# Reordering the head of a quantised graph block: weight statistics, constants, fillers and the early tiles of x

## The diff under test

VectorE computes the reciprocals of the scalars ahead of the weight statistics and then takes the four statistics in a row; the other constants (`cst`) are made by ScalarE, in eight activations ahead of the weight's centring. VectorE zeroes `xq` first of all, and TensorE's twelve first fillers read `xq` in place of the identity and `two_i`. The statistics of x's second, third and fourth tile change places: the second's come behind the weight's variance, the third's behind the weight's quantisation with its aggregate behind the first support's quantisation, the fourth's behind that. x's second tile is quantised before the fourth tile's statistics.

```diff
 # ScalarE
             act.dma_start(par[:], scalars).then_inc(par_loaded, 16)
+            act.wait_ge(cst_done, 1)
+            nc.scalar.activation(cst[:, 4:5], rec[:, 1:2], ACT.Copy, scale=WGT_LEVELS).then_inc(cst_done, 1)
...
+            act.wait_ge(cst_done, 8)
+            nc.scalar.activation(cst[:, 3:4], cst[:, 5:6], ACT.Copy, scale=1.0 / ACT_LEVELS).then_inc(cst_done, 1)
             act.wait_ge(wgt_mean, 1)
 # VectorE
+            nc.vector.memset(xq[:], 0.0).then_inc(filler_ready, 1)
+            dve.wait_ge(par_loaded, 16)
+            nc.vector.reciprocal(rec[:], par[:]).then_inc(cst_done, 1)
             for i in range(KC):
                 dve.wait_ge(wgt_loaded[i], 16)
                 nc.vector.bn_stats(wst[:, i, :], wgt[:, i, :]).then_inc(wgt_stat, 1)
-                if i == 0:
-                    dve.wait_ge(par_loaded, 16)
-                    nc.vector.reciprocal(rec[:], par[:]).then_inc(cst_done, 1)
...
-                if i == 2:
-                    nc.vector.tensor_scalar(cst[:, 4:5], rec[:, 1:2], WGT_LEVELS, None, ALU.mult).then_inc(cst_done, 1)
...
             nc.vector.tensor_copy(wmv[:, 2:3], bank[:, 1, 0:1]).then_inc(wgt_mean, 1)
-            moments_x(0, 1)
             dve.wait_ge(wgt_avg, 3)
             nc.vector.tensor_scalar(wmv[:, 5:6], bank[:, 2, 0:1], -D * D / (D * D - 1.0), None,
                                     ALU.mult).then_inc(wgt_stat, 1)
+            moments_x(0, 1)
             aggregate_x(0, 1)
-            moments_x(0, 2)
             dve.wait_ge(wgt_rstd, 1)
...
-            aggregate_x(0, 2)
             dve.wait_ge(wgt_scaled, 1)
...
-            nc.vector.tensor_scalar(cst[:, 3:4], cst[:, 5:6], 1.0 / ACT_LEVELS, None, ALU.mult).then_inc(cst_done, 1)
-            stats_x(0, 3)
+            moments_x(0, 2)
             quantise_x(0, 1)
             quantise_support(0, 0)
+            aggregate_x(0, 2)
+            moments_x(0, 3)
             split_lo(0, 0, 0)
+            aggregate_x(0, 3)
             quantise_x(0, 2)
             quantise_support(0, 1)
             stats_x(1, 0)
 # TensorE
-            pe.wait_ge(ident_ready, 2)
-            keep_busy(12)
-
+            pe.wait_ge(filler_ready, 1)
+            for _ in range(12):
+                nc.tensor.matmul(bank[:, 5, :], xq[:, 0, 0:P], xq[:, 1, :], start=True, stop=True)
             pe.wait_ge(ones_ready, 1)
             pe.wait_ge(ident_ready, 3)
             pe.wait_ge(wgt_stat, KC + 1)
```

More of the change, by code:

```diff
@@ L143, in quantised_gnn_block @@
         par_loaded, stored, stored_last = sem("par_loaded"), sem("stored"), sem("stored_last")
-        ident_zero, ident_ready, ones_ready, columns_ready, cst_done = (
-            sem(s) for s in ("ident_zero", "ident_ready", "ones_ready", "columns_ready", "cst_done"))
+        ident_zero, ident_ready, ones_ready, columns_ready, cst_done, filler_ready = (
+            sem(s) for s in ("ident_zero", "ident_ready", "ones_ready", "columns_ready", "cst_done", "filler_ready"))
         wgt_stat, wgt_avg, wgt_rstd, wgt_mean = sem("wgt_stat"), sem("wgt_avg"), sem("wgt_rstd"), sem("wgt_mean")
@@ L676, in _ @@
             act.dma_start(par[:], scalars).then_inc(par_loaded, 16)
+            act.wait_ge(cst_done, 1)
+            nc.scalar.activation(cst[:, 4:5], rec[:, 1:2], ACT.Copy, scale=WGT_LEVELS).then_inc(cst_done, 1)
+            nc.scalar.activation(cst[:, 0:1], rec[:, 2:3], ACT.Copy, scale=ACT_LEVELS).then_inc(cst_done, 1)
+            nc.scalar.activation(cst[:, 2:3], rec[:, 3:4], ACT.Copy, scale=ACT_LEVELS).then_inc(cst_done, 1)
+            nc.scalar.activation(cst[:, 6:7], par[:, 2:3], ACT.Copy, scale=par[:, 1:2]).then_inc(cst_done, 1)
+            nc.scalar.activation(cst[:, 7:8], rec[:, 0:1], ACT.Copy, scale=par[:, 0:1]).then_inc(cst_done, 1)
+            act.wait_ge(cst_done, 5)
+            nc.scalar.activation(cst[:, 1:2], cst[:, 6:7], ACT.Copy,
+                                 scale=1.0 / (ACT_LEVELS * WGT_LEVELS)).then_inc(cst_done, 1)
+            act.wait_ge(cst_done, 6)
+            nc.scalar.activation(cst[:, 5:6], cst[:, 7:8], ACT.Copy, scale=par[:, 3:4]).then_inc(cst_done, 1)
+            act.wait_ge(cst_done, 8)
+            nc.scalar.activation(cst[:, 3:4], cst[:, 5:6], ACT.Copy, scale=1.0 / ACT_LEVELS).then_inc(cst_done, 1)
             act.wait_ge(wgt_mean, 1)
@@ L686, in _ @@
             normalise_x(0, 1)
-            act.wait_ge(cst_done, 5)
+            act.wait_ge(cst_done, 9)
             relu_support(0, 0)
@@ L960, in _ @@
                 nc.vector.bn_stats(wst[:, i, :], wgt[:, i, :]).then_inc(wgt_stat, 1)
-                if i == 0:
-                    dve.wait_ge(par_loaded, 16)
-                    nc.vector.reciprocal(rec[:], par[:]).then_inc(cst_done, 1)
[L964 to L969, removed]
-                if i == 2:
-                    nc.vector.tensor_scalar(cst[:, 4:5], rec[:, 1:2], WGT_LEVELS, None, ALU.mult).then_inc(cst_done, 1)
-                    nc.vector.tensor_scalar(cst[:, 5:6], rec[:, 0:1], par[:, 0:1], par[:, 3:4], ALU.mult,
-                                            ALU.mult).then_inc(cst_done, 1)
             dve.wait_ge(wgt_stat, KC)
@@ L986, in _ @@
                                     ALU.mult).then_inc(wgt_stat, 1)
+            moments_x(0, 1)
             aggregate_x(0, 1)
-            moments_x(0, 2)
             dve.wait_ge(wgt_rstd, 1)
-            dve.wait_ge(cst_done, 6)
+            dve.wait_ge(cst_done, 9)
             nc.vector.tensor_tensor(wmv[:, 7:8], wmv[:, 6:7], cst[:, 4:5], ALU.mult).then_inc(wgt_stat, 1)
```

## The program it belongs to

```python
# layer 1: input h = relu(layernorm(x)), quantised to 4 bits; weight standardised and quantised
w_norm   = (weight - mean(weight)) / std(weight, ddof=1)
weight_q = round(abs(clip(w_norm / wgt_alpha, -1, 1)) * 7) / 7 * sign(w_norm) * wgt_alpha
h_q      = round(minimum(h / act_alpha, 1) * 15) / 15 * act_alpha
support  = relu(h_q @ weight_q)
sup_q    = round(minimum(support / act_alpha2, 1) * 15) / 15 * act_alpha2
x = x + (adj / s) @ sup_q * s
# layer 2: the symmetrised, degree-normalised adjacency on both sides
h   = relu(layernorm(x))
A   = D @ ((adj + adj.T) * 0.5 + I) @ D        # D = diag(degree ** -0.5)
x   = x + (adj @ A) @ h
```

## The kernel as it stood

| | before |
|---|---|
| time, median of 3 runs | 484.42 us (484.32 to 484.82) |
| profiled execution: its time | 484.35 us |
| profiled execution: its span | 482.4 us |
| TensorE busy | 473.8 us (98%) |
| VectorE busy | 348.1 us (72%) |
| ScalarE busy | 246.7 us (51%) |
| GpSimd busy | 85.3 us (18%) |
| chain that ended last, by engine | PE 96%, DVE 2%, DMA 1% |
| granted TensorE clock, mean | 0.999 of full speed |

### Its profile

How to read it: one execution, slowest core, us unless ns; L and a number is a source line. 1 busy time by engine, 2 the same in 40 slices (tenths; PEclk the granted TensorE clock), 3 DMA queues, 4 the chain that set the end, 5 groups by cost and what they waited for, 6 DMA issues and landing times.

```text
span 482.4 us, 6395 instructions
## 1 busy us (share of the span) xinstructions
PE 473.8 (98%) x2117; PEld 377.9 (78%) x2117; DVE 348.1 (72%) x495; ACT 246.7 (51%) x389; POOL 85.3 (18%) x155
## 2 busy tenths in 40 slices
PE   7899999999999999999999999999999999999996
PEld 2466677888888888888888888888888888888885
DVE  6998887567668966655767665439988858757684
ACT  4797777886599555532231231116685343344430
POOL 4545520121510320000000000003500200403300
PEclk9999999999999999999999999999999999999999
DMA  8987578998999455556555666637994797998984
GB/s 268 364 298 258 194 202 265 343 383 232 294 301 337 155 204 175 179 201 206 198 175 184 204 210 191 237 126 203 194 238 132 173 268 237 212 271 207 269 184 184
DMA packets 45689, 110.41 MB, mean 229 GB/s; under 512 B 4193, under 2 KB 6241, under 8 KB 45665
## 3 DMA queue, kind: packets, MB, share of 16 engines
q1 hardware_dynamic: 38848, 97.27, 60.7%
q0 software_dynamic: 6528, 12.58, 14.8%
q10 hardware_dynamic: 288, 0.26, 0.2%
HBM read 105.91 MB, written 4.19 MB: 228 GB/s over the span
## 4 chain that ended last, share of the span: by engine, by line
PE 96%; DVE 2%; DMA 1%; SPq 0%; issue 0%; ACT 0%; DVEq 0%
PE bank L1395 60%; PE bank L1496 32%; PE bank L1353 3%; DMA wgt<-in_weight 1%; PE bank L1342 1%; PE bank L1366 1%; DVE bn L801 1%; SPq L318 0%; DVE xq L828 0%; DVE y L820 0%; DVE wgt L997 0%; DVE wst L960 0%; DVE wgt_q L1008 0%; DVE x_sb L1330 0%; DVE wgt L1005 0%
## 5 line engine op out<-in xcount | busy, mean ns | idle before, releaser
L1395 PE MATMUL bank<-moving,w_hi 128*128 (+1 forms) x762 | 256.7, 391 | 0.0
L1395 PE MATMUL bank<-moving,w_lo 128*128 128x512 f32 (+1 forms) x506 | 197.1, 389 | 0.0
L1395 PEld LDWEIGHTS bank<-moving,w_hi 128*128 128x128 f32 x762 | 143.0, 188 | 30.8 <-DVE w_lo L868 0.6
L868 DVE TENSOR_TENSOR w_lo<-stage_t,w_hi 128x640 fp32r<-128x640 f32 (+2 forms) x78 | 78.3, 1004 | 81.7 <-ACT w_hi L604 81.6
L604 ACT ACTIVATE w_hi<-stage_t 128x640 fp32r<-128x640 f32 (+2 forms) x78 | 68.7, 880 | 122.7 <-PE bank L1395 114.2
L1395 PEld LDWEIGHTS bank<-moving,w_lo 128*128 128x128 f32 x506 | 95.0, 188 | 19.3
L1496 PE MATMUL bank<-w_hi,moving 128*128 128x512 f32 x304 | 93.7, 389 | 0.0
L1496 PEld LDWEIGHTS bank<-w_hi,moving 128*128 128x128 f32 x304 | 57.0, 188 | 12.1 <-DVE w_lo L942 0.2
L1496 PE MATMUL bank<-w_lo,moving 128*128 128x512 f32 x152 | 59.1, 389 | 0.0
L1496 PE MATMUL bank<-third_hi,moving 128*128 128x512 f32 x144 | 44.4, 389 | 0.0
L502 POOL DMA_DIRECT2D stage_a<-in_adj_t x8 | 10.4, 1311 | 177.4 <-DMA stage_a<-in_adj_t 153.4
(11 more groups left out here) (128 smaller groups left out, 453.0 us busy)
## 6 DMA issues: line engine op xcount, KB each, us to landing
stage_t<-in_adj_t SPq DMA_DIRECT2D x38, 512.0 KB, 3.8
stage_a<-in_adj SPq DMA_DIRECT2D x30, 512.0 KB, 4.8
stage_a<-in_adj_t SPq DMA_DIRECT2D x28, 512.0 KB, 5.4
stage_t<-in_adj_t SPq DMA_DIRECT2D x32, 320.0 KB, 5.4
stage_a<-in_adj SPq DMA_DIRECT2D x16, 448.0 KB, 6.1
stage_t<-in_adj_t SPq DMA_DIRECT2D x16, 384.0 KB, 5.6
stage_a<-in_adj SPq DMA_DIRECT2D x16, 384.0 KB, 5.4
stage_t<-in_adj_t POOLq DMA_DIRECT2D x12, 512.0 KB, 11.3
```

Of the source, the lines that this page charges most:

```text
L868: nc.vector.tensor_tensor(lo[:, first:cols], from_transpose(c, n, j)[:, first:cols], hi[:, first:cols].bitcast(F32), ALU.subtract).then_in ...
L1395: mm = nc.tensor.matmul(bank[:, t % BANKS, :], w[:, i * P:(i + 1) * P], mov, start=(first and m == 0), stop=(last and m == len(passes) - 1))
```

## A guess before measuring

TensorE, gapless once the products have begun, was taken to bound the kernel, so a later start reaches the end whole: 484.4 + 1.5 net = 485.9 us, with a range of 484.4 to 486.7 us.

## Measured

Run time stayed within half a per cent, up by 0.35%.

| | before | after |
|---|---|---|
| time, median | 484.32 us (484.18 to 484.84) | 486.34 us (485.7 to 487.59) |
| ratio, 95% interval | | 1.0035 (1.0026 to 1.0045) |
| profiled execution: time, span | 484.35, 482.4 us | 486.52, 484.7 us |
| TensorE busy | 473.8 us | 474.0 us |
| granted TensorE clock, mean | 0.999 | 0.996 |

The changed kernel is slower by 0.35% by the ratio, that is 1.7 us (0.0035 x 484.3). The two medians of the table lie 2.0 us apart; against 484.57 us, the median of the kernel before over the 24 executions that the experiments use, it is 1.8 us. TensorE has the same work; it starts it later.

The account below looks back on a forecast made before the run.

Parts of the forecast that it names:

- What bounds the stage: TensorE has no idle time once the products have begun; only its gapless start can move, and that shift reaches the end whole.
- 1.4 to 2.2 us of delay: TensorE resumes that much later, as the third tile's late bias holds up ScalarE and VectorE behind it.
- 1.5 to 2.3 us for GpSimd's four operations: Estimated time of GpSimd's small operations on the third tile; before, they took 2.3 us, partly slowed.
- 1.5 us net: Likeliest total loss: TensorE's later resumption, less 0.1 to 0.3 us of an earlier start.
- 0 to 0.3 us for taking the constants off VectorE: Gain from an earlier fourth weight statistic, only if its weights are there; their landing was put at 6.33 us.
- The second support product: Comes forward by roughly 0.4 us through quantising x's second tile earlier, which only lengthens the gap behind it.
- the 0.1 to 0.3 us that it took off for an earlier start: Gain in the head, subtracted from TensorE's 1.4 to 2.2 us delay.
- The other side: If GpSimd's third-tile bias precedes ScalarE, the earlier second tile and up to 0.3 us of statistics remain gains: about 483.8 us.

## Looking back

### Why the prediction was right

**The main cause.** The changed order puts the aggregate of x's third tile on VectorE behind the quantisation of the first support. GpSimd needs that aggregate to make the tile's scale and bias, ScalarE needs those to normalise it, and behind this normalisation stand the next high part and the second support, so the late aggregate holds up TensorE. The new order alone, on the kernel before, took 486.41 us (ratio to the kernel before 1.0037, 1.0023 to 1.0051), as much as the full change with 486.34 us; with that one aggregate moved forward again, the changed kernel took 484.52 us (0.9998, 0.9988 to 1.0007).

**What bounds the stage.** The prediction held that a shift of TensorE's start reaches the end whole. It did, to within 0.3 us: from the beginning of its gapless run to the end of the span, the kernel before, the changed one and four variants needed 460.1 to 460.4 us.

**The size.** It counted 1.4 to 2.2 us of delay, from an estimate of 1.5 to 2.3 us for GpSimd's four operations on the third tile, and 1.5 us net. In the changed kernel those four took 1.67 us (17.85 to 19.52), TensorE waited 1.53 us to turn the third tile and again for the second low part. The order alone delayed the gapless run by 1.71 us, counted from VectorE's aggregate of the weight statistics, since the weights land at a different time in each execution. Forecast 485.9 us, measured 486.34 us.

**The gains.** It saw that the weight statistics wait for the weights and allowed 0 to 0.3 us for taking the constants off VectorE; nothing of it shows in the times. With the constants gone, VectorE idled 0.61 us until the fourth weight chunk landed. The second support product did move forward: from the weights' aggregate it began 10.12 us later before (17.20 - 7.08) and 9.74 us later with the new order alone (16.64 - 6.90), 0.38 us. That only lengthened the wait behind it, as the prediction said. So the 0.1 to 0.3 us that it took off for an earlier start was the one term that failed.

**The other side.** It held that if GpSimd handed over the third tile's bias before ScalarE reached that tile, the kernel would end at 483.8 us. With the aggregate forward the time was that of before: even then ScalarE waited 0.20 to 0.23 us for the bias, so the third tile still set the pace and the earlier second tile bought nothing. So no run with the new order quite met the condition, and the 483.8 us stay untested.

**What it missed.** The granted clock. The twelve first fillers began 1.08 us sooner (1.47 us; 2.55 us before) and were through by 5.9 us, TensorE stood idle for 1.95 us, and the granted clock was 0.74 of full speed from 6.5 to 13 us; and the two short products for the weights' variance began 1.65 us after the weights' aggregate (9.11 - 7.46) where they had taken 1.28 us (8.36 - 7.08). Eighteen fillers in place of twelve kept the clock at 1.00, and the head was 0.42 us shorter in that profile, but the medians don't show it: 486.36 us with eighteen, 486.34 us with twelve, and 484.55 against 484.52 us with the aggregate forward. What the clock costs stays open: in the changed kernel the three executions at a mean clock of 1.000 took 485.7 to 485.9 us and the four below it 486.3 to 487.6 us, yet with eighteen fillers all were at 0.998 or more and went from 485.3 to 486.6 us all the same. Weights that land late would lengthen the idle time, and so lower the clock, and lengthen the head by themselves; that would fit both. The kernel with the aggregate forward points the same way: its executions at a lower clock were 0.48 us longer in the mean (484.61 and 484.13), yet in its profile, at a lower clock, the gapless run came only 0.08 us later after the weights' aggregate than in the profile with eighteen fillers at full clock. No run separates the two.

### What to carry to other kernels

Before an instruction is moved back on one engine, follow its result through the others: an operation of 0.18 us on VectorE was the start of a chain over GpSimd and ScalarE, in which GpSimd's part alone took 1.67 us. Bringing one tile forward pays only if the next tile isn't the one that binds. Taking work off an engine that waits for a DMA gained nothing here; look for the idle time that it will leave. Fillers that should keep a clock up have to last until the real work comes, though here that moved no median.

### What the runs showed of the hardware

The granted clock of TensorE fell where the first fillers ended well ahead of the real work, and fillers on zeros hold it as others do. With 18 fillers on the zeroed buffer (0.64 us idle ahead of the first real product) the stretch from 6.5 to 13 us was granted 1.00; with 12 it was 0.74 in the changed kernel (1.95 us idle) and 0.76 with the aggregate forward (1.09 us idle), means between the two levels of 1.2 and 2.4 GHz. The first real product in these three profiles, in the order changed kernel, aggregate forward, 18 fillers:

```profile
7.87 0.35 PE L1418 MATMUL bank<-wmv,centre_w 128*128 128x1 f32 x2 [1.95 <-DVE wmv L979]
...
7.78 0.35 PE L1418 MATMUL bank<-wmv,centre_w 128*128 128x1 f32 x2 [1.09 <-DVE wmv L979]
...
8.03 0.35 PE L1418 MATMUL bank<-wmv,centre_w 128*128 128x1 f32 x2 [0.64 <-DVE wmv L979]
```

In the changed kernel the clock was down soon after, at 0.66 from 8 to 9 us and 0.50 from 9 to 11 us; with the aggregate forward it stood at 1.00 until 9 us and at 0.50 only from 10 to 13 us. The length of an idle time alone doesn't tell: the 1.53 us ahead of the third tile's turning left the clock at 1.00 from 20 to 25 us. The lines on TensorE, first before, then after, show both levels on the same two fillers of 512 columns (L1406 and L1410):

```profile
7.93 0.59 PE L1406 MATMUL bank<-two_i,ident 128*128 128x512 bf16 x2
8.36 0.28 PE L1418 MATMUL bank<-wmv,mean_w 128*128 128x1 f32 x2
```

```profile
8.30 1.01 PE L1410 MATMUL bank<-two_i,ident 128*128 128x512 bf16 x2
9.11 0.42 PE L1422 MATMUL bank<-wmv,mean_w 128*128 128x1 f32 x2
```

0.59 us became 1.01 us. The Trainium skill, in "TensorE: Matmul & The Clock Gate", section "What's actually happening", says that "the default state is throttled, and activity releases the throttle"; these runs agree, with 1.00 granted behind eighteen fillers and 0.74 behind twelve.

GpSimd's small operations on 128x1 took very different times: the product of mean and scale 0.51 us beside VectorE's split of an adjacency tile (18.75 us in the changed kernel), 0.19 us for the next tile at 20.37 us. The Trainium skill, in "GPSIMD Engine Reference", section "Specifications", says that the two engines share their ways into the on-chip memory and that VectorE's instructions with two inputs there get in the way; the split is one of those, and the 0.51 us agrees.

The fourth weight chunk arrived at different times in executions of the same loads. Where its statistic waited for it, that began between 6.35 us (before) and 6.89 us (18 fillers); with the new order alone the chunk was there by 6.18 us at the latest.
